# Heads' transposes moved between two halves of the second feed-forward product

## What was changed

The second feed-forward product of graph `k-2`, four tiles of five matmuls, is split in two calls of two tiles each. The four transposes of the heads of graph `k` move from behind the transposes of the hidden input to the place between the two calls. The waits for the four hidden tiles, three instructions in a row ahead of the product, become one wait for the last of them. ScalarE's, VectorE's and GpSimd's programs are the same.

```diff
-                def fed_down(b):
-                    pe.wait_ge(yT_sb, 2 * b + 2)
-                    if b >= 2:
-                        pe.wait_ge(zh_ready, b - 1)
-                    for f in range(FC):
-                        if f == 0 or f >= 2:
-                            pe.wait_ge(hT_sb, FC * b + max(f, 1) + 1)
-                    for t in range(NT):
+                def fed_down(b, half):
+                    if half == 0:
+                        pe.wait_ge(yT_sb, 2 * b + 2)
+                        if b >= 2:
+                            pe.wait_ge(zh_ready, b - 1)
+                        pe.wait_ge(hT_sb, FC * (b + 1))
+                    for t in range(2 * half, 2 * half + 2):
                         ps, at = down[b % 2][:, t * P:(t + 1) * P], slice(t * P, (t + 1) * P)
                         nc.tensor.matmul(ps, yT_b2[:, b % 2, at], centre[:], start=True, stop=False)
                         for f in range(FC):
                             mm = nc.tensor.matmul(ps, hT[:, b % 2, f, at], w2T_c[:, f], start=False, stop=(f == FC - 1))
-                    mm.then_inc(ff2_ps, 1)
+                    if half == 1:
+                        mm.then_inc(ff2_ps, 1)
...
                     if live(k):
                         ctx_turned(k)
                     if live(k - 2):
-                        fed_down(k - 2)
+                        fed_down(k - 2, 0)
+                    if live(k):
+                        heads_turned(k)
+                    if live(k - 2):
+                        fed_down(k - 2, 1)
                     if live(k - 5):
                         ranks(k - 5)
...
                     if live(k - 1):
                         y_turned(k - 1)
-                    if live(k):
-                        heads_turned(k)
                     if live(k - 1):
                         fed_up(k - 1, 0)
```

## The program it belongs to

```python
def _L0_gnn_ref(x, adj, Wqkv, bqkv, Wo, bo, ln1_g, ln1_b, W1, b1, W2, b2, ln2_g, ln2_b):
    ...
    attn = jax.nn.softmax(scores, axis=-1)
    ctx = jnp.einsum('bhqk,bhkd->bhqd', attn, v)
    ctx = ctx.transpose(0, 2, 1, 3).reshape(B, N, DIM)
    attn_out = ctx @ Wo.T + bo
    x = _layernorm(x + attn_out, ln1_g, ln1_b)
    ff = jax.nn.relu(x @ W1.T + b1) @ W2.T + b2
    x = _layernorm(x + ff, ln2_g, ln2_b)
    return x
...
x = x + _L0_gnn_ref(_layernorm(x, axis=-1), adj, ...)
x = x + _L0_ffn_ref(_layernorm(x, axis=-1), ...)
x = x + _L1_gnn_ref(_layernorm(x, axis=-1), L1_gnn_adj, adj, L1_gnn_weight, L1_gnn_bias)
x = x + _L1_ffn_ref(_layernorm(x, axis=-1), ...)
```

## Baseline

| | |
|---|---|
| median of 3 runs | 1814.09 us (1813.95 to 1816.36) |
| profiled execution, its own time | 1820.39 us |
| span of the profiled execution | 1818.3 us |
| TensorE busy | 1381.3 us (76%) |
| VectorE busy | 1210.0 us (67%) |
| ScalarE busy | 998.2 us (55%) |
| GpSimd busy | 1012.7 us (56%) |
| first transposes of `after_attention` | from 614.74 us |
| its last second product starts | 843.9 us |

### One profiled run, no edit

One profiled execution on the slowest core, in us unless ns is written; L12 is line 12 of the kernel. 1 busy time (PEld: TensorE's weight loads), 2 busy tenths in 40 slices (PEclk: granted clock), 3 DMA queues, 4 the chain that ended last, 5 costly groups with the idle time before them and its releaser, 6 DMA issues. The chain is left out here.

```text
span 1818.3 us, 30556 instructions
## 1 busy us (share of the span) xinstructions
PE 1381.3 (76%) x8001; PEld 833.9 (46%) x8013; DVE 1210.0 (67%) x4318; ACT 998.2 (55%) x1933; POOL 1012.7 (56%) x977
## 2 busy tenths in 40 slices
PE   2899999999999499997187872365766169999920
PEld 1343343343343268776165551243443147777720
DVE  5777777777775258997277763576665247777737
ACT  2377776776776267675166552344443047878720
POOL 5666757767630316777367776135556616667640
PEclk7599999999999799998599997576666579999975
DMA  7767667676751424432466652634421247667639
GB/s 207 203 195 209 180 202 226 192 235 210 200 166 36 139 87 134 136 90 71 156 191 198 205 187 75 188 100 128 141 72 61 103 181 236 225 233 235 218 106 292
DMA packets 214193, 302.35 MB, mean 166 GB/s; under 512 B 24241, under 2 KB 132529, under 8 KB 209073
## 3 DMA queue, kind: packets, MB, share of 16 engines
q1 hardware_dynamic: 188320, 244.02, 44.5%
q0 software_dynamic: 24064, 56.47, 9.5%
q10 hardware_dynamic: 1680, 0.41, 0.1%
HBM read 186.39 MB, written 114.15 MB: 165 GB/s over the span
## 5 line engine op out<-in xcount | busy, mean ns | idle before, releaser
L1657 POOL DMA_INDIRECT y_d<-e_ys,e_goal x312 | 336.9, 1080 | 201.5 <-DVE e_ys L1725 120.6
L549 DVE CUSTOM_DVE_ANT_0 a_junk<-a_s,a_nm 128x512 bf16<-128x512 f32 x512 | 333.9, 687 | 144.1 <-PE a_s L653 143.5
L464 ACT ACTIVATE a_pt<-a_s 128x512 f32<-128x512 f32 x512 | 277.4, 596 | 158.0 <-PE a_s L674 157.5
L1764 ACT ACTIVATE e_h_high<-e_ps_h,e_pack 128x512 fp32r<-128x512 f32 x234 | 163.6, 699 | 90.0 <-PE e_ps_h L1801 89.9
L1709 DVE TENSOR_TENSOR e_h_low<-e_h_full,e_h_high 128x512 fp32r<-128x512 f32 x234 | 161.5, 690 | 75.0 <-ACT e_h_full L1765 75.0
L653 PE MATMUL a_s<-a_ks,a_qs 48*128 48x512 f32 x512 | 191.6, 580 | 9.1 <-DVE a_parts L568 3.1
L1765 ACT ACTIVATE e_h_full<-e_ps_h,e_pack 128x512 f32<-128x512 f32 x234 | 164.1, 701 | 0.0
L1218 POOL DMA_INDIRECT xs_d<-f_xo,f_slot_i x128 | 124.4, 972 | 71.2 <-DVE f_slot_i L1448 36.2
L828 POOL DMA_INDIRECT xs_d<-g_xo,g_rslot_i x128 | 124.4, 972 | 48.7 <-issue 44.9
L684 PE MATMUL a_ps_c<-a_pt,a_va 128*32 128x512 f32 x1024 | 136.5, 604 | 0.0
L674 PE MATMUL a_s<-a_nm,a_eye_less 64*128 64x512 bf16 x512 | 130.8, 391 | 0.9
(11 more groups left out here) (302 smaller groups left out, 3208.9 us busy)
## 6 DMA issues: line engine op xcount, KB each, us to landing
e_pack<-split_d SPq DMA_DIRECT2D x39, 1026.5 KB, 5.5
qk_d<-a_parts SPq DMA_DIRECT2D x96, 256.0 KB, 3.5
e_xs<-xs_d SPq DMA_DIRECT2D x78, 260.0 KB
e_pack<-split_d SPq DMA_DIRECT2D x39, 513.5 KB, 3.7
a_adj_i<-adj SPq DMA_DIRECT2D x16, 1024.0 KB, 8.8
a_qs<-qk_d SPq DMA_DIRECT2D x64, 192.0 KB, 4.1
a_ks<-qk_d SPq DMA_DIRECT2D x64, 192.0 KB, 5.1
adjT_d<-a_adjT SPq DMA_DIRECT2D x16, 512.0 KB, 6.3
```

What stands on the lines that cost most here:

```text
L464: nc.scalar.activation(pt[:, m], s2[hh][:], ACT.Exp).then_inc(exp_done, 1)
L549: nc.vector.tensor_tensor_reduce(out=junk[:, n % 4], in0=s1[bank["scores", u, j]][:], in1=mask_of(u // GROUPS)[:, qt], scale=1.0, scalar=- ...
L1657: g.indirect_dma_start(y_d, bass.IndirectOffsetOnAxis(goal[:, h, t:t + 1], 0), ys[:, h, t], None).then_inc(y_out[h], 16)
L1764: nc.scalar.activation(h_high[:, h, f], ps_h[n % 4][:], func, bias=bias)
```

## Expected

Behind attention, TensorE was taken to set the early turns (12.81 us) and a GpSimd-VectorE loop the later ones (13.48 us). The sum was 1814.1 + 2.6 = 1816.7 us, range 1813.6 to 1820.2 us.

## On the chip

About level: a run takes 0.34% more time than it did.

The changed kernel takes 1823.33 us (median of 20 runs, 1817.76 to 1826.43) against 1816.11 us for the kernel before (20 runs, 1813.95 to 1821.71). The ratio is 1.0034 with a 95% interval of 1.0025 to 1.0044, which is 6.2 us (4.5 to 8.0) more. The change makes the kernel slower. The runs of one kernel scatter by some 8 to 9 us, so a single traced execution says nothing about the total: the traced one of the changed kernel has a span of 1819.5 us, only 1.2 us above that of before. What the trace does show, to a few hundredths of a microsecond, is each turn of the changed stage.

What follows compares the result with a forecast made beforehand.

Steps and rivals of the forecast that it cites:

- the mechanism: TensorE's wait for ScalarE's hidden-input copy stays 0.87 us instead of 0.43 us; its turn grows 0.44 us to 13.25 us.
- the loop in the middle: GpSimd and VectorE's 13.48 us loop covers TensorE's 13.25 us turn; later ranks fall into the cast's 2.62 us.
- where the loop begins and ends: Price paid until the scatters of 704.08 us: turns 1 to 5 and turn 6's rank, 6 x 0.44 = 2.6 us.
- the base: Time of the kernel before, to which the predicted 2.6 us was added: 1814.1 us.
- The rival: Later loop does not hide the delay: 15 turns pay 0.44 us, 6.6 us, giving 1820.7 us; chance of slower 0.28.

Runs made afterwards that it cites:

- the second comparison: The changed kernel timed once more against the kernel before in a session of its own: 1820.88 us against 1816.62 us, ratio 1.0028 (1.0013 to 1.0043).

## Review

### Why the prediction was wrong

**What costs.** The change makes the kernel slower, by 6.2 us (4.5 to 8.0) in one comparison and 5.1 us (2.4 to 7.8) in another, where 2.6 us was predicted. About half of it, 3.2 us, is seen in the traces of the changed stage; the other half is not. The cause that the runs show is an idle gap on TensorE that the moved work used to fill. Behind the hidden input's transposes TensorE must wait for ScalarE's copy before the first feed-forward product. Before, the four transposes of the heads ran in that wait and left 0.43 us of it; with the heads moved ahead, 0.87 us is left, and the turn grows from 12.81 to 13.25 us where TensorE sets it. With the heads moved and the product left whole, the wait was 0.87 us and the kernel took 1.0021 times the time (1.0010 to 1.0032). With the product split and the heads left in place, the wait was 0.43 us and the ratio 1.0002 (0.9991 to 1.0013). With the heads in the middle, and the hidden input's transposes also moved, ahead of the second half and of the ranks, these filled the gap, the wait was gone, the stage was 5.1 us shorter than with the change and the ratio was 1.0000 (0.9988 to 1.0012).

**Right: the mechanism and its size in a turn.** The prediction said that the wait would go from 0.43 to 0.87 us, that a turn set by TensorE would take 13.25 us, and that nothing would be won since ScalarE copies the heads behind the hidden input as before. The wait and the turn are in the trace of the changed kernel to the hundredth, and ScalarE's copy of the heads still starts behind that of the hidden input (at 677.45 and 676.77 us in turn 4).

**Right: the loop in the middle hides it.** From turn 6 to turn 13 a loop of GpSimd and VectorE sets the period: GpSimd scatters a turn's rows once VectorE has written their slots, then does two sums, and a small cast of VectorE, which the next slots need, lasts until the second sum ends. The prediction took this loop of 13.48 us to cover a TensorE turn of 13.25 us. GpSimd's scatters of two turns did stay 13.47 us apart. From the start of turn 2 to the first scatter the changed kernel is 1.76 us behind, and nine turns later still 1.69 us. VectorE's small cast, which ends with GpSimd's second sum, absorbed the later ranks. VectorE's timeline of the kernel before and VectorE's and GpSimd's of the changed kernel, turn 10:

```profile
754.19 0.19 DVE L1439 TENSOR_TENSOR f_pos<-f_small,base 128x32 f32<-128x32 f32 x1
```

```profile
755.80 0.19 DVE L1439 TENSOR_TENSOR f_pos<-f_small,base 128x32 f32<-128x32 f32 x1 [0.44 <-PE f_small L1573]
755.91 2.13 DVE L1440 CAST f_xo<-f_ix 128x4 f32<-128x4 uint32 x1
```

```profile
756.73 1.28 POOL L1212 TENSOR_TENSOR f_x<-f_x,f_c_r 128x512 f32<-128x512 f32 x1
```

VectorE, which waited for nothing here before, now waits 0.44 us for the ranks, and its cast is shorter by about that: 2.13 us instead of 2.62 us. Both casts end when the sum ends (here at 758.0 us).

**Wrong: where the loop begins and ends.** The prediction let the price stop at the scatters of turn 6, since their wait of 1.81 us instead of 1.11 us seemed to show that they came behind TensorE's chain. It counted turns 1 to 5 and the ranks of turn 6, 6 x 0.44 = 2.6 us, and put the last turns at nothing, as if the loop of 13.48 us lasted to the end. The changed kernel has the same wait of 1.81 us, and the same 14.33 us since the scatters of turn 5. Those scatters were already set by the loop, so the sixth 0.44 us is not paid; in turn 6 it was another VectorE operation, a sum, that GpSimd's sums held up. VectorE's and GpSimd's timelines of the kernel before, turn 6:

```profile
698.96 0.68 DVE L1407 TENSOR_TENSOR f_x<-f_zh,f_g_r 128x512 f32<-128x512 f32 x1
699.67 3.17 DVE L1410 TENSOR_TENSOR f_x<-f_x 128x512 f32<-128x512 f32 x1
702.76 0.18 DVE L1439 TENSOR_TENSOR f_pos<-f_small,base 128x32 f32<-128x32 f32 x1
```

```profile
699.76 1.28 POOL L1208 TENSOR_TENSOR f_xn<-f_xn,f_bo_c 128x512 f32<-128x512 f32 x1
701.00 1.28 POOL L1212 TENSOR_TENSOR f_x<-f_x,f_c_r 128x512 f32<-128x512 f32 x1
```

So the price ahead of the loop is 1.76 us from turn 2 on and 0.44 us in turn 1 (9.07 to 9.51 us from its start to the first product; one of five traces with the old order has 9.49 us, and one with the heads moved 9.89 us).

That turn 1 pays 0.44 us too is luck. In the kernel before its first product has no wait that could grow. In the changed kernel turn 1 has no second product yet, so TensorE comes to the heads before VectorE has normalized them:

```profile
636.67 1.11 PE L1500 MATMUL f_into<-identf,f_cn 128*128 128x128 f32 x4 [4.67 <-DVE f_cn L1352]
```

The hidden input's transposes, which stand behind them now, start 7.51 us after the turn's start instead of 7.05 us.

What was left out is the end. In the last turns GpSimd has one sum less (here that of turn 14 of the kernel before), the scatters come 12.25 us apart, and TensorE sets the slots again:

```profile
808.32 1.28 POOL L1212 TENSOR_TENSOR f_x<-f_x,f_c_r 128x512 f32<-128x512 f32 x1
```

VectorE's timelines of turn 15, before and after:

```profile
820.93 0.19 DVE L1439 TENSOR_TENSOR f_pos<-f_small,base 128x32 f32<-128x32 f32 x1 [0.58 <-PE f_small L1573]
821.04 0.85 DVE L1440 CAST f_xo<-f_ix 128x4 f32<-128x4 uint32 x1
```

```profile
822.95 0.19 DVE L1439 TENSOR_TENSOR f_pos<-f_small,base 128x32 f32<-128x32 f32 x1 [1.28 <-PE f_small L1573]
823.06 0.16 DVE L1440 CAST f_xo<-f_ix 128x4 f32<-128x4 uint32 x1
```

The cast of 0.16 us is held up by nothing: the delay is no longer hidden in it, and VectorE's wait for the ranks is 0.7 us longer. By the last scatter the changed kernel is 2.80 us behind from turn 2 on. So the last turns, which the prediction put at nothing, cost another 1.1 us. With turn 1 the price in the stage is 3.2 us, where the prediction had 2.6 us. Five traces with the heads moved and the gap left open bear it out: 241.5 to 241.9 us from the start of turn 2 to the last scatter, against 238.7 to 239.0 us in five traces with the order of before.

**Wrong: the base.** The prediction added to 1814.1 us, the median of three runs. Over 20 runs the kernel before takes 1816.1 us. This alone puts the forecast 2.0 us too low, and the range with it: its upper end of 1820.2 us was 4.1 us above the later base. Yet the later base and the 3.2 us together give 1819.3 us, which the range still holds. What took the measured 1823.33 us out of it is the part that stays open.

**Open: the other 3 us.** 3.2 us are shown in the stage; the comparison measures 6.2 us, with 4.5 as its lower end. The rest was looked for and not found, and its cause stays open. Behind the last scatter the traces of full kernels take 932.5 to 935.5 us with the old order (three traces) and 927.8 to 933.6 us with the heads moved and the gap left open (three traces), so in the traces the later stages take no longer. Two kernels cut off behind the first experts, before and changed, differ by 5.3 us in the means of five runs each, 1134.5 and 1139.9 us, with single runs as close as 1137.1 and 1137.2 us; that is too few to tell 5.3 from 3.2 us, but it speaks for a rest that lies ahead of the experts, if there is one. In the whole kernel with the gap filled it may be there as well: its stage is 1.9 us shorter than before, turn 1 included, and its time is not, though the interval of 0.9988 to 1.0012 leaves room for 1.9 us. A lower clock over the whole run does not explain it: in the second comparison the mean of the runs' granted clocks is 0.8635 with the change and 0.8632 without. Ahead of the experts, turn 0 takes 13.84 to 17.80 us whatever the order. In turn 1 TensorE's granted clock is at half its level (0.50, so 1.2 GHz) and rises to the full 2.4 GHz at a moment that varies: from the first product to the start of turn 2 it took 5.6 to 6.8 us in five traces of the old order and 6.3 to 7.5 us in six with the heads moved. If the moved transposes also make the clock rise later, this would be part of it; with so few traces and a spread of that size it is not shown.

**The rival.** The prediction named a price in all 15 turns, 6.6 us, as the strongest way to a slower end. Its total is near the measured one, but its reason is not what the traces show: the loop did hide the delay, and from turn 2 on the heads were normalized in time.

### What to carry to other kernels

Before work is moved to an earlier place, look at what its old place was hiding: four transposes that seemed to stand in the way covered half of a wait for another engine's copy, and moving them gave back nothing, since that engine's order was not changed. When a copy by another engine is needed, put the step that starts it ahead of something long enough to cover it; half of the second product covered the wait here and made good the loss, though no gain over the kernel before was measured. And read a pipeline turn by turn to its end: which loop sets its period can change from the first turns to the middle and again in the last ones, and a delay hidden in the middle can come back where the loop gets shorter.

### What the runs showed of the hardware

Some of VectorE's operations stretch to the end of GpSimd's sums. A sum over a tile of 512 columns took 0.69 us alone and 3.17 us beside GpSimd's two sums of 1.28 us each; a cast of four columns took 0.16 us alone and up to 2.64 us beside them. Not every operation does: the addition that reads the ranks from PSUM took 0.19 us at 755.80 us in the changed kernel, with GpSimd's first sum running from 755.50 us for 1.28 us. The Trainium skill, GPSIMD Engine Reference, section Specifications, says that GpSimd shares its SBUF interfaces with VectorE and contends with VectorE instructions that have two SBUF inputs or run in a 2-port mode. The trace agrees for the sum, which has two SBUF inputs, with the 3.17 us. The cast has one input, and no run here shows in which mode it ran. That so small a cast is held until both sums are done, and so closes a loop over two engines, was not expected: in turn 10 of the changed kernel it starts at 755.91 us, between the starts of the two sums, and ends with the second.
